# Weighted values of the second attention with the dims on partitions

### What is the reference?

```python
hidden = jnp.concatenate([context, latents], axis=1)
q = (latents @ Wq.T).reshape(b, q_len, H, HD)          # H, KV, HD = 16, 4, 96
k = (hidden @ Wk.T).reshape(b, s_len, KV, HD)
v = (hidden @ Wv.T).reshape(b, s_len, KV, HD)
...
scores = jnp.einsum('bkgqd,bksd->bkgqs', q, k) * scale
attn = jax.nn.softmax(scores.astype(jnp.float32), axis=-1).astype(q.dtype)
out = jnp.einsum('bkgqs,bksd->bkgqd', attn, v)
out = out.reshape(b, H, q_len, HD).transpose(0, 2, 1, 3).reshape(b, q_len, H * HD)
return out @ Wo.T
```

### Which lines change?

The weighted values change sides. The values become the stationary operand, 128 keys by 32 dims, and the probabilities the moving operand, 128 keys by 512 columns (four query heads of 128 tokens). The four key heads r write 32 partitions each of one PSUM bank. So there are four outputs per batch, each made of two parts of the keys and four heads: the denominators (a matrix of ones in place of the values, so each of the 32 partitions of a head holds the denominator) in `po`, and three parts u of 32 dims in three of the four banks `pst`. VectorE takes one reciprocal of `po` over 128x512 and multiplies it into `o_t`, which already has dims on partitions; the transposes and their copies on ScalarE go, and so do the buffer `o` and the waits of the exponentials for the weighted values. `wo` is loaded with its rows in the order that fits the new partitions, in 16 loads of 32 partitions. The orders of TensorE, ScalarE and VectorE are written anew: all weighted values of a batch stand in one place, after the first part of the next queries; `scores` of the next batch waits for the last normalization, because it writes the same banks; eight output tiles instead of six stand in their own cycle, around the two halves of the scores.

```diff
-    return loads + [(wv, a["l2_wv"], landed), (wo, a["l2_wo"], landed)]
+    loads.append((wv, a["l2_wv"], landed))
+    for r in range(KV2):
+        for m in range(4):
+            to = wo[32 * r:32 * r + 32, :, :].rearrange("p (n m) o -> p m n o", m=4)
+            loads.append((to[:, m], a["l2_wo"][32 * m:32 * m + 32, U2 * r:U2 * r + U2, :], landed))
+    return loads
...
-        v = sb("v_ones", [P, 2, KV2, HD2 + 1])
+        v = sb("v", [P, 2, KV2, HD2])
+        ones32 = sb("ones32", [P, 32])
...
-        pt1 = sb("p_t_lat", [P, 2, D])
-        rec = sb("rec", [P, 2, G2])
-        o = sb("o", [P, W2])
-        ot = sb("o_t", [P, OT, P])
+        pt1 = sb("p_t_lat", [P, KV2, D])
+        rec = sb("rec", [P, D])
+        ot = sb("o_t", [P, U, D])
...
-                def weighted_values(b, r, first=False):
-                    if r == 0:
-                        after(pe, s_v, b * 2 + 2)
+                def weighted_values(b, first=False):
+
+
+                    after(pe, s_v, b * 2 + 2)
+                    after(pe, s_pt, b * 8 + 8)
                     if not first:
-                        after(pe, s_o, b * 4 + r)
...
+                        after(pe, s_rec, b)
+                    for out, of in [(po, lambda part, r: ones32[:, :])] + \
+                            [(pst[:, u, :], lambda part, r, u=u: v[:, part, r, 32 * u:32 * u + 32]) for u in range(U)]:
+                        for part, p in enumerate((pt0, pt1)):
+                            for r in range(KV2):
+                                mm = nc.tensor.matmul(out[row(r), :], of(part, r), p[:, r, :], start=(part == 0),
+                                                      stop=(part == 1), skip_group_check=True)
+                        mm.then_inc(s_pv, 1)
...
-                        mm = nc.tensor.matmul(py[:, :], ot[:, t, :], wo[:, t, :], start=(t == 0), stop=(t == OT - 1))
+                        g, u = t // U, t % U
+                        mm = nc.tensor.matmul(py[:, :], ot[:, u, g * P:(g + 1) * P], wo[:, t, :], start=(t == 0),
+                                              stop=(t == OT - 1))
...
-                        output(b - 1, range(6, OT))
+                        output(b - 1, range(8, OT))
                     scores_t(b, 1)
                     if last:
-                        for r in range(KV2):
-                            weighted_values(b, r)
-                        o_transposed(b, 0, (s_ot, b * 3))
-                        o_transposed(b, 1)
-                        o_transposed(b, 2, (s_ot, b * 3 + 1))
+                        weighted_values(b)
                         output(b, range(OT), (s_x, b))
                         return
-                    queries(n, 0, None if first else (s_ot, b * 3))
-                    weighted_values(b, 0, first)
+                    queries(n, 0, (s_kt, b * 3 + 2))
+                    weighted_values(b, first)
                     queries(n, 1)
-                    weighted_values(b, 1)
+                    values(n, 0, None if first else (s_x, b))
                     queries(n, 2, (s_qt, b * 3 + 4))
-                    weighted_values(b, 2)
                     keys(n, 0, (s_qt, b * 3 + 5))
-                    weighted_values(b, 3)
                     keys(n, 1, (s_qt, b * 3 + 6))
                     keys(n, 2, (s_kt, b * 3 + 4))
-                    values(n, 0, None if first else (s_x, b))
-                    o_transposed(b, 0, (s_kt, b * 3 + 5))
-                    o_transposed(b, 1, (s_kt, b * 3 + 6))
-                    scores(n, 0, (s_pt, b * 8 + 8))
-                    o_transposed(b, 2, (s_ot, b * 3 + 1))
                     values(n, 1, (s_v, b * 2 + 3))
+                    scores(n, 0, (s_ot, b * 3 + 3))
+                    output(b, range(0, 3), (s_v, b * 2 + 4))
                     scores(n, 1)
-                    output(b, range(0, 3), (s_v, b * 2 + 4))
-                    maxima_as_rows(n, (s_ot, b * 3 + 2))
                     output(b, range(3, 6))
+                    maxima_as_rows(n, (s_kt, b * 3 + 6))
+                    output(b, range(6, 8))
...
+                def reciprocals(b):
+                    after(dve, s_pv, b * 4 + 1)
+                    nc.vector.reciprocal(rec[:, :], po[:, :]).then_inc(s_rec, 1)
+
+                def normalized(b, u):
+                    if u == 0:
+                        after(dve, s_rec, b + 1)
+                    after(dve, s_pv, b * 4 + (u + 2))
+                    nc.vector.tensor_tensor(ot[:, u, :], pst[:, u, :], rec[:, :], ALU.mult).then_inc(s_ot, 1)
...
                     rounding(b, 2, (0, 1))
-                    for r in range(KV2):
-                        normalized(b, r)
...
+                    reciprocals(b)
+                    for u in range(U):
+                        normalized(b, u)
+                    if not last:
+                        queries16(b + 1, 0)
+                    rounding(b, 2, (2,))
+                    rounding(b, 3, (0,))
+                    if not last:
+                        queries16(b + 1, 1)
+                        values(b + 1, 0)
+                    rounding(b, 3, (1,))
+                    if not last:
+                        queries16(b + 1, 2)
+                        keys16(b + 1, 0)
+                    rounding(b, 3, (2,))
                     if not last:
                         keys16(b + 1, 1)
                         keys16(b + 1, 2)
-                        front(b + 1)
+                        front(b + 1, values0=False)
```

More of the change, by code:

```diff
@@ L1721, in exponential @@
                     after(act, s_st, b * 8 + (4 * part + r + 1))
-                    if part == 1 and r >= 2:
-                        after(act, s_pv, b * 4 + (r - 1))
-                    nc.scalar.activation(pt1[:, r % 2, :] if part else pt0[:, r, :], pst[:, r, :], ACT.Exp,
+                    nc.scalar.activation((pt1 if part else pt0)[:, r, :], pst[:, r, :], ACT.Exp,
                                          scale=float(HD2) ** -0.5).then_inc(s_pt, 1)
-                def o_stored(b, n):
-                    after(act, s_tp, b * 3 + (n + 1))
-                    nc.scalar.copy(ot[:, 4 * n:4 * n + 4, :],
-                                   pb[:, n % 2, :].rearrange("p (g t) -> p g t", g=4)).then_inc(s_ot, 1)
                 def cycle(b, last=False):
@@ L1737, in cycle @@
                         static_copies(b + 1)
-                    exponential(b, 1, 0)
-                    exponential(b, 1, 1)
+                    for r in range(KV2):
+                        exponential(b, 1, r)
                     if not last:
-                        queries(b + 1, 0)
-                    exponential(b, 1, 2)
-                    if not last:
-                        queries(b + 1, 1)
-                    exponential(b, 1, 3)
-                    if not last:
-                        queries(b + 1, 2)
+                        for u in range(U):
+                            queries(b + 1, u)
                         for u in range(U):
                             keys(b + 1, u)
-                    for n in range(OT // 4):
-                        o_stored(b, n)
                 static_copies(0)
@@ L1802, in maxima_spread, with front @@
                                             ALU.mult).then_inc(s_nmb, 1)
-                def normalized(b, r):
-                    after(dve, s_pv, b * 4 + (r + 1))
-                    og = po[:, 0:G2 * (HD2 + 1)].rearrange("p (g e) -> p g e", g=G2)
-                    nc.vector.reciprocal(rec[:, r % 2, :], og[:, :, HD2]).then_inc(s_rec, 1)
-                    after(dve, s_rec, b * 4 + (r + 1))
-                    nc.vector.tensor_tensor(o[:, r * G2 * HD2:(r + 1) * G2 * HD2].rearrange("p (g e) -> p g e", g=G2),
-                                            og[:, :, 0:HD2], rec[:, r % 2, :].rearrange("p (g a) -> p g a", a=1)
-                                            .broadcast_to([P, G2, HD2]), ALU.mult).then_inc(s_o, 1)
-                def front(b):
-                    values(b, 0)
-                    maxima(b, 0)
-                    values(b, 1)
+                def reciprocals(b):
[6 more added lines that the diff above has]
+                    nc.vector.tensor_tensor(ot[:, u, :], pst[:, u, :], rec[:, :], ALU.mult).then_inc(s_ot, 1)
+                def front(b, values0=True):
+                    if values0:
+                        values(b, 0)
+                        maxima(b, 0)
+                        values(b, 1)
+                    else:
+                        values(b, 1)
+                        maxima(b, 0)
                     maxima(b, 1)
@@ L1843, in cycle @@
                     rounding(b, 2, (0, 1))
-                    for r in range(KV2):
-                        normalized(b, r)
-                        if not last:
-                            (keys16 if r == 3 else queries16)(b + 1, r % 3)
-                        if r == 0:
-                            rounding(b, 2, (2,))
-                            rounding(b, 3, (0,))
```

(6 more changed lines are left out.)

27 lines of the change are left out of this document (4 added, 23 removed).

### What did one profiled run look like?

The page is one execution under the profiler, slowest core; times in us unless marked ns, Lnnn a source line. Parts: engine busy times, 40 slices in busy tenths (PEclk is TensorE's granted clock), DMA queues, the critical chain, the costliest instruction groups (busy, mean ns, idle before and its releaser), DMA issues. The chain is left out here.

```text
span 1695.7 us, 26587 instructions
## 1 busy us (share of the span) xinstructions
PE 1434.3 (85%) x8867; PEld 887.1 (52%) x8875; DVE 1014.6 (60%) x1651; ACT 356.0 (21%) x705; POOL 69.9 (4%) x101
## 2 busy tenths in 40 slices
PE   0799957999999986798899999999687789996565
PEld 0566723444444435565677776667443656652232
DVE  2677657787783117333476676666534256767886
ACT  0333322111113003100211212211111223322221
POOL 4000001000000000000000000000004000000000
PEclk9899966999999997899999999999888799997887
DMA  5000000110100008100000000000220000000000
GB/s 207 1 1 0 1 23 33 38 38 19 37 14 1 0 15 182 71 0 0 18 27 22 26 26 20 26 20 18 79 35 1 1 1 1 0 0 1 12 19 19
DMA packets 52312, 44.56 MB, mean 26 GB/s; under 512 B 38498, under 2 KB 38690, under 8 KB 51363
## 3 DMA queue, kind: packets, MB, share of 16 engines
q1 hardware_dynamic: 52258, 43.85, 8.7%
HBM read 41.74 MB, written 2.10 MB: 26 GB/s over the span
## 5 line engine op out<-in xcount | busy, mean ns | idle before, releaser
L924 DVE TENSOR_SCALAR f_side<-f_chunk 128x1536 f16<-128x1536 f32 x165 | 148.2, 955 | 45.4 <-PE f_sum L768 44.1
L768 PE MATMUL f_sum<-f_side,f_diag 128*128 128x512 f16 x495 | 122.4, 390 | 8.1 <-DVE f_side L924 6.7
L768 PEld LDWEIGHTS f_sum<-f_side,f_diag 128*128 128x128 f16 x495 | 48.1, 100 | 90.4 <-issue 44.7
L1565 PE MATMUL a_ps_b<-h_all,weights_a 128*128 (+1 forms) x768 | 90.5, 276 | 1.2 <-PEq L124 1.2
L1565 PEld LDWEIGHTS a_ps_b<-h_all,weights_a 128*128 128x128 f32 x768 | 87.5, 192 | 5.9 <-issue 5.9
L1653 PE MATMUL a_ps_y<-weights_a,a_o_t 128*128 128x512 f32 x192 | 87.0, 599 | 2.8 <-DVE a_v_ones L1785 2.0
L787 PE MATMUL f_gate<-h_all,f_w_t 128*128 128x512 f32 (+1 forms) x176 | 86.7, 593 | 0.0
L787 PE MATMUL f_up<-h_all,f_w_t 128*128 128x512 f32 (+1 forms) x176 | 79.6, 592 | 0.0
L839 PE MATMUL f_sum<-weights_a 128*128 128x512 f32 (+1 forms) x176 | 75.7, 592 | 0.0
L446 PE MATMUL a_o<-weights_a 128*128 128x128 f32 x512 | 71.3, 291 | 0.0
L382 PE MATMUL a_proj<-h_all,a_wqk 128*128 (+1 forms) x64 | 36.0, 675 | 40.8 <-PEq L375 39.5
(11 more groups left out here) (334 smaller groups left out, 2664.8 us busy)
## 6 DMA issues: line engine op xcount, KB each, us to landing
f_chunk<-in_l_w SPq DMA_DIRECT2D x30, 256.0 KB, 3.1
weights_a<-in_l_wgu SPq DMA_DIRECT2D x16, 232.0 KB
weights_a<-in_l_wq SPq DMA_DIRECT2D x48, 64.0 KB, 2.4
weights_a<-in_l_wo SPq DMA_DIRECT2D x1, 3072.0 KB, 11.8
weights_a<-in_l_wd SPq DMA_DIRECT2D x16, 192.0 KB, 3.1
x_res<-in_x SPq DMA_DIRECT2D x1, 2048.0 KB, 8.2
ctx_nat<-in_ctx SPq DMA_DIRECT2D x1, 2048.0 KB, 13.5
ctx_tr<-in_ctx_tr SPq DMA_DIRECT2D x4, 512.0 KB, 13.6
```

Source lines behind the costliest of these rows:

```text
L768: mm = nc.tensor.matmul(psum[:, j, :], diag[:, k, :], side[:, k % RING, j * D:(j + 1) * D], start=(k == 0), stop=(k == LEVELS - 1), skip_g ...
L924: nc.vector.tensor_scalar(side[:, k % RING, :], wch[:, u, :], bounds[k], steps[k][0], ALU.is_le if k < ZERO else ALU.is_gt, ALU.mult).then ...
L1565: mm = nc.tensor.matmul(pb[:, u % 2, g * P:(g + 1) * P], wq_of(k, u, g), h_t[:, k, bass.ds(b * P, P)], start=(k == 0), stop=(k == KT - 1))
```

### What were the times without the change?

| | |
|---|---|
| median of 3 runs | 1702.91 us (1700.91 to 1710.1) |
| profiled execution, its own time | 1697.46 us |
| its span in the trace | 1695.7 us |
| TensorE matmuls busy | 1434.3 us (85% of the span) |
| TensorE weight loads busy | 887.1 us (52%) |
| VectorE busy | 1014.6 us (60%) |
| ScalarE busy | 356.0 us (21%) |
| mean granted clock of TensorE | 0.925 of full speed |

### Faster or slower?

The kernel now needs 0.74% less time.

The changed kernel takes 1690.44 us (median of 15 runs, 1686.56 to 1698.35), the kernel before 1704.03 us in the same series (15 runs, 1700.91 to 1711.42). The ratio is 0.9926, 95% interval 0.991 to 0.9942: faster by 0.7%; the medians lie 13.6 us apart. The profiled execution took 1687.59 us, its span 1685.9 us. The forecast was 1688 us, range 1680 to 1699.

What follows compares the result with a forecast made beforehand. TensorE was taken to bound the second attention's loop. Seven cycles at 1.2 us (8.4 us) plus 6.5 us in the last batch made 14.9 us off the 1702.91 us median: 1688 us, range 1680 to 1699.

Steps and rivals of the forecast that it cites:

- What bounds: Second attention's loop: TensorE sets the time, busy 49.67 of 50 us; other engines count only once TensorE waits for them.
- The term of the weighted values: TensorE, each batch: eight groups of four products in the new form take 7.3 us, bounds 7.0 to 8.0 us.
- four products of a group run beside each other: TensorE's weighted values: one product per key head, four together taking 0.88 us, as in the third attention.
- The term of a cycle: TensorE in the loop: 8.50 us removed against 7.3 added, 1.2 us less for each of seven batches.
- three tiles, 2.7 us, cover the two reductions, 2.4 us: Loop: three output tiles behind each half of the scores keep TensorE busy during VectorE's two reductions, 2.7 against 2.4 us.
- rival B: TensorE's weighted values: weight loads not hidden in long runs of groups, 56 us more, 1744 us; chance 0.05.
- rival C: Loop: VectorE becomes the bound, its reciprocal and successors reaching the scores late; 6 us late gives 1709 us; chance 0.06.
- The 3.0 us to spare: Loop: VectorE finishes normalization and rounding at 35.5 us, TensorE reaches the next scores at 38.5 us.
- The last batch: Last four score products to first output product: 17.6 us falls to 10.8; saving put at 6.5 us, or 3.4 if VectorE is late.
- The loads: SP, first attention's stage before: 16 output-weight loads instead of one are free; at most 3.2 us if SP stalls.

Runs made afterwards that it cites:

- heads outermost: Changed kernel with the loop over key heads outermost in the weighted values, so eight products of one head follow each other; 1811.26 us.
- parts inside the heads: Changed kernel with the two key parts of one head following each other inside each set of eight products; 1690.74 us.
- three reciprocals: Changed kernel with VectorE taking the reciprocal of the denominators twice more, into buffers that nobody reads; 1704.20 us.
- two reciprocals: Changed kernel with VectorE taking the reciprocal of the denominators once more, into a buffer that nobody reads; 1688.18 us.

### Why was the prediction right, step by step?

**What bounds.** Right. TensorE is full before and after, and one group less on it shortens the cycle by one group.

**The term of the weighted values.** 7.3 us were taken; the run takes 7.00 us and the query products in front of it 0.09 us longer (3.77 against 3.68), 7.09 in all, near the lower bound. The groups keep 0.86 us through the whole run; the 0.98 us of the earlier trace rows stands only behind the last (0.97). The forecast's step that four products of a group run beside each other holds, as the run with heads outermost shows by its price when they can't (22.52 us).

**The term of a cycle.** 1.2 us were forecast, 1.07 came. By the products it should have been 8.50 - 7.09 = 1.41, and the gap for the values' copy fell from 0.33 to 0.24 us. Against that stand the twelve output tiles, which take 11.09 us instead of 10.67: the step "three tiles, 2.7 us, cover the two reductions, 2.4 us" was too narrow. VectorE starts them 0.23 us after the scores and the transpose follows 0.3 us after their end, so the second three tiles take 2.89 us (1029.93 - 1027.04), some 0.2 us of it a wait (three tiles took 2.65 to 2.67 us in the kernel before). The rest is spread over the shorter rows of tiles.

**Weight loads (rival B).** It fell. It would have decided from 1.11 us per group; a group takes 0.86. The four loads of one pass lie within 0.13 us while products run (timeline of the weight loads):

```profile
998.47 0.13 PEld L1639 LDWEIGHTS a_ps_o<-a_p_t_lat,a_ones 128*32 128x32 f32 x4 [0.30 <-issue]
998.90 0.13 PEld L1639 LDWEIGHTS a_ps_st<-a_p_t_ctx,a_v 128*32 128x32 f32 x4 [0.30 <-issue]
```

The rule that the prediction weighed, in the Trainium skill (TensorE: Matmul & The Clock Gate, Part 3: Packing small matmuls), again disagrees with the trace: all row groups are the same and the loads are hidden. The same part of the Trainium skill says that products start strictly in the order of the program; the run with the parts inside the heads shows otherwise for products of different column groups.

**VectorE (rival C).** It fell too: no wait of the scores on VectorE. The reciprocal (timeline of VectorE, changed kernel) took 3.35 us and started 1.6 us after the group behind the denominators (999.33), as foretold:

```profile
1000.94 3.35 DVE L1781 RECIPROCAL a_rec<-a_ps_o 128x512 f32<-128x512 f32 x1
```

The 3.0 us to spare were too few, 5.7 by the run with three reciprocals. VectorE begins its rounding 0.86 us ahead of the transposed scores and not with them, the normalization is 0.4 us shorter (5.41 us against 5.8), and the stretch behind it is 11.2 us of work and not 12, once its own 3.30 us of waits for others (0.52, 0.54, 1.15, 1.09) close up. That explains 2.1 of the 2.7 us. Some 0.4 us more goes because the added reciprocals close up with the instructions beside them: the multiplies start 9.69 us after the reciprocal there and 3.60 us in the changed kernel, 6.1 us later for 6.5 us of work. The last 0.2 us stays open.

**The last batch.** 10.8 us were forecast, 10.54 came. By that the saving is 17.6 - 10.8 = 6.8 us; the 6.5 us that went into the sum is a slip, and 7.04 came. The price was right, but most of the saving is not the column form's: 5.45 us of it came to the old form too, with banks, buffers and order alone.

**The loads.** Free, as forecast: SP ends its 16 issues at 685.09 (7.70 us, 0.48 each), the stage's last VectorE instruction stands at 688.96.

**What was missing.** The 0.6 us in the layernorm. It is in the change (the buffer of ones shrinks from 128x776 to 128x32) and was not priced, since it stands on an engine with nothing to do. With it the terms are 7.70 + 6.99 + 0.59 = 15.28 us against 8.4 + 6.5 = 14.9. That the sum came so near is in part luck: the cycles gave 0.7 us less than forecast, the last batch 0.5 and the layernorm 0.6 us more.

### What carries over to other kernels?

In a loop that one engine fills, a change is worth the start-to-start time that it takes off that engine; a shape's price is best taken from a place in the same kernel where instructions of this shape already follow each other. Work of the last batch, with nothing beside it, is a chain of waits: try banks and buffers of its own and another order for it before changing its form. Moving work to an idle GpSimd pays if its result is asked for late: the same addition gained nothing where TensorE had to wait 1.45 us for it, and 1.50 us a cycle one part of the dims later.

### What was not expected of the hardware?

- Products that write different groups of 32 columns start out of program order: with the parts inside the heads, the third, fifth and seventh product of the program started with the first, and the second 0.89 us after it. Eight products of one group in a row were too many to pass: the next group's first started with two of them still to run.
- GpSimd's memset of 128x776 (0.74 us) made two VectorE instructions 0.6 us longer, and its additions made others take two to three times as long (0.69 to 1.45 us, 0.42 to 1.49 us), while a reduction beside them kept its 0.69 us. The Trainium skill (SBUF — State Buffer, Who interferes with whom) says that the two engines share one pair of ports, that VectorE's scaling and copying instructions can contend for it, those with two inputs in SBUF do so with a GpSimd instruction that reads SBUF, and reductions do not. The trace agrees in these instructions.
- The granted clock of the same stretch differs between executions. In the first cycle, ten microseconds that follow a wait of TensorE for VectorE (2.46 us in both) had 1.00 in the changed kernel and 0.79 with two reciprocals, whose first cycle took 48.53 us instead of 45.82 (the added reciprocal comes later than that stretch). The first cycle had 1.00 in the kernels before and after and 0.93 to 0.95 in all ten experiments; why is not shown. By stretch, in the changed kernel and in the one with two reciprocals:

```profile
844.64:854.64 10.00, 9.24 (x74) 6.00 (x67) 9.52 (x21) 5.15 (x10) 0.00 (x0) 1.00 0.22 62
```

```profile
840.91:850.91 10.00, 9.23 (x57) 3.89 (x50) 9.52 (x21) 3.29 (x7) 0.00 (x0) 0.79 0.20 57
```
